# 64-wide attention: two heads of a pair in one tile, scores on the row halves of the array, maxima in a three-bank ring

**Trace summary.** The page is one execution under the profiler, slowest core; times in us unless marked ns, Lnnn a source line. Parts: engine busy times, 40 slices in busy tenths (PEclk is TensorE's granted clock), DMA queues, the critical chain, the costliest instruction groups (busy, mean ns, idle before and its releaser), DMA issues. The chain is left out here.

```text
span 5106.4 us, 44760 instructions
## 1 busy us (share of the span) xinstructions
PE 3492.8 (68%) x13662; PEld 1809.8 (35%) x13757; DVE 2345.5 (46%) x3949; ACT 1231.1 (24%) x1647; POOL 1170.1 (23%) x699
## 2 busy tenths in 40 slices
PE   2442748999999999422445699925885587477497
PEld 1222423333334333111123588822331122122386
DVE  2454434454554545576534111135664585486201
ACT  0212212323323232111211122201321055045132
POOL 1100022444444545300010311132435000100112
PEclk7665868999999999755666799966997699689698
DMA  4120110000000000101220444420001400400244
GB/s 99 32 38 0 37 43 21 25 15 21 15 21 24 12 24 0 33 17 40 28 44 29 171 173 173 170 81 12 21 1 39 50 1 1 66 1 1 75 174 151
DMA packets 131094, 252.68 MB, mean 49 GB/s; under 512 B 28715, under 2 KB 91440, under 8 KB 118048
## 3 DMA queue, kind: packets, MB, share of 16 engines
q1 hardware_dynamic: 110624, 128.81, 10.9%
q0 software_dynamic: 20352, 122.43, 6.3%
HBM read 162.74 MB, written 41.16 MB: 40 GB/s over the span
## 5 line engine op out<-in xcount | busy, mean ns | idle before, releaser
L811 POOL TENSOR_TENSOR l1x_added<-l1x_added,l1x_probs 128x1024 f32<-128x1024 f32 x256 | 606.2, 2368 | 594.0 <-ACT l1x_probs L982 581.8
L888 PE MATMUL l1x_slots<-l1x_Q,l1x_K 128*128 128x512 f32 x1152 | 560.5, 609 | 3.1 <-DMA l1x_Q<-l1x_neg 3.1
L982 ACT ACTIVATE l1x_probs<-l1x_slots 128x1024 f32<-128x1024 f32 x288 | 295.0, 1024 | 758.4 <-PE l1x_slots L888 600.5
L1049 DVE TENSOR_REDUCE l1x_mx_half<-l1x_for_max 128x1 f32<-128x512 f32 x512 | 328.6, 686 | 216.1 <-PE l1x_for_max L861 123.3
L516 DVE TENSOR_REDUCE l3a_halves<-l3a_for_max 128x1 f32<-128x512 f32 x512 | 331.0, 687 | 75.8 <-PE l3a_for_max L368 73.9
L454 ACT ACTIVATE l3a_probs<-l3a_scores 128x1024 f32<-128x1024 f32 x256 | 258.9, 1023 | 342.1 <-PE l3a_scores L406 340.4
L900 PE MATMUL l1x_pv<-l1x_probs,l1x_V 128*64 128x512 f32 x1152 | 317.6, 630 | 1.7
L888 PEld LDWEIGHTS l1x_slots<-l1x_Q,l1x_K 128*128 128x128 f32 x1152 | 215.7, 196 | 234.9 <-issue 225.0
L368 PE MATMUL l3a_for_max<-l3a_KS,l3a_QS 128*128 128x512 bf16 x490 | 219.4, 453 | 87.8 <-DVE l3a_halves L516 44.2
L2068 DVE TENSOR_TENSOR l2f_hh<-l2f_sg,l2f_hid 128x256 f32<-128x256 f32 x184 | 77.6, 421 | 294.5 <-ACT l2f_sg L1966 294.5
L861 PE MATMUL l1x_for_max<-l1x_Kb,l1x_Qb 128*128 128x512 bf16 x466 | 160.9, 410 | 48.8 <-DVE l1x_mx_half L1049 44.6
(11 more groups left out here) (560 smaller groups left out, 5468.7 us busy)
## 6 DMA issues: line engine op xcount, KB each, us to landing
l1x_lT<-l1x_lT_all SPq DMA_DIRECT2D x15, 1024.0 KB
l0x_QS<-l0x_parts SPq DMA_DIRECT2D x24, 256.0 KB
l1x_w<-in_l_qkv SPq DMA_DIRECT2D x16, 384.0 KB, 3.1
l2x_QS<-l2x_parts SPq DMA_DIRECT2D x24, 256.0 KB
l3a_QS<-l3a_parts SPq DMA_DIRECT2D x24, 256.0 KB
l3a_KS<-l3a_parts SPq DMA_DIRECT2D x24, 256.0 KB
slots_in<-zeros POOLq DMA_DIRECT2D x1, 5888.0 KB, 25.2
l2f_xg<-slots_in SPq DMA_DIRECT2D x23, 256.0 KB
```

The costliest lines, as they stand in the source:

```text
L811: ins = nc.gpsimd.tensor_tensor(added[h][:], added[h][:], p, ALU.add)
L888: last = nc.tensor.matmul(out[:, e * HALF:(e + 1) * HALF], K[i][e][:, kt * P:(kt + 1) * P], Q[i][e][:, h * HALF:(h + 1) * HALF], start=Tru ...
L982: nc.scalar.activation(probs[:, (2 * i + n) % PROBS, :, :].rearrange("p e n -> p (e n)"), s2[m % 2], ACT.Exp).then_inc(s["exp_done"], 1)
L1049: ins = nc.vector.tensor_reduce(mx_half[:, j % 2, col:col + 1], for_max[:, k % 2, :], AX.X, ALU.max)
```

**Starting point.**

| | before |
|---|---|
| timed runs | 5102.19, 5104.59, 5109.98 us; median 5104.59 us |
| profiled execution | span 5106.4 us, mean granted TensorE clock 0.816 |
| busy in the span | TensorE 3492.8, VectorE 2345.5, ScalarE 1231.1, GpSimd 1170.1 us |
| layer 1, score products start | 817.3 to 2092.7 us |
| layer 3, score products start | 3547.3 to 3896.7 us |
| layer 1, row maxima on VectorE | 512 reductions of 128 x 512, mean 686 ns |
| layer 1, stretch 650 to 780 us (ahead of the projections) | GpSimd busy 31.38 us, granted clock 0.63 |

**Computes.**

```python
# layer 1; x is the context here, latents the normalised stream
ln = layer_norm(latents, g_l, b_l); xn = layer_norm(x, g_x, b_x)
q = split_heads(ln @ Wq) * 64 ** -0.5
k, v = split_heads(jnp.split(jnp.concatenate([xn, ln], 1) @ Wkv, 2, -1))
sim = jnp.einsum('bhid,bhjd->bhij', q, k)
sim = jnp.where(full_mask[:, None, None, :], sim, max_neg)   # full_mask is true for the stream's keys
out = jnp.einsum('bhij,bhjd->bhid', softmax(sim), v)
return layer_norm(out.reshape(b, m, INNER) @ Wout, g_o, b_o)
# layer 3: the same with q, k = rmsnorm(q, q_gamma) * SCALE, rmsnorm(k, k_gamma), and + b_out without the last norm
```

**Change tried.** The two heads of a pair share one Q, one K and their bf16 copies, head e on partitions 64e to 64e+63. Score products of head e run with a row tile position of 64e, each with 64 rows. The maximum is no longer a row of Q: its negation is split into three bf16 terms, which are placed in rows 64e to 64e+2 of a tile `shift` and added to the scores by a bf16 product with a tile of ones. The mask of the context keys becomes a bias of the exponential, and in the maxima a one-row product into the same bank. The maxima run as steps of two (both heads), in a ring of three PSUM banks that also holds the transpose and the row sums. Evacuations and casts handle both heads in one instruction. In layer 3 the maxima start two items earlier in the unit.

```diff
-    STEPS = 2 * (2 * NT + 2)
+    STEPS = 2 * NT + 2
+    RING = 3
...
-            start = PROJ_AT[-1] + 2
+            start = PROJ_AT[-1] + 2 if rms is None else PROJ_AT[-1]
...
                 sp.wait_ge(s["neg_ready"], n + 1)
                 for e in range(2):
-                    sp.dma_start(Q[i][e][65:66, :], neg[NT * e:NT * e + NT, :]).then_inc(s["max_placed"], 16)
+                    for part in range(3):
+                        row = 64 * e + part
+                        sp.dma_start(shift[i][row:row + 1, :], neg_parts[NT * e:NT * e + NT, part, :]).then_inc(s["max_placed"], 16)
...
-            def max_step(k, i, at):
+            def max_step(k, i, at, u, r):
...
-                if k >= 2:
-                    pe.wait_ge(s["max_done"], at * STEPS + k - 1)
-                if j < 2 * NT:
-                    t, h = divmod(j, 2)
-                    last = nc.tensor.matmul(for_max[:, k % 2, :], Qb[i][e][:, t * P:(t + 1) * P], Kb[i][e][:, h * CH:(h + 1) * CH],
-                                            start=True, stop=True)
+                if t < NT:
+                    pe.wait_ge(s["ring_done"], r * BODY_RING + u + 2)
+                    for e in range(2):
+                        d = slice(64 * e, 64 * e + 64)
+                        last = nc.tensor.matmul(ring[:, (u + e) % RING, :], Qb[i][d, t * P:(t + 1) * P], Kb[i][d, h * CH:(h + 1) * CH],
+                                                start=True, stop=True, tile_position=(64 * e, 0))
...
                         out = slot(m, r)
+                        for e in range(2):
+                            d = slice(64 * e, 64 * e + 64)
+                            nc.tensor.matmul(out[:, e * HALF:(e + 1) * HALF], K[i][d, kt * P:(kt + 1) * P],
+                                             Q[i][d, h * HALF:(h + 1) * HALF], start=True, stop=False, tile_position=(64 * e, 0))
                         if n == 0:
-                            pe.wait_ge(s["max_placed"], at * 32 + 32)
+                            pe.wait_ge(s["max_placed"], at * 96 + 96)
                         for e in range(2):
-                            last = nc.tensor.matmul(out[:, e * HALF:(e + 1) * HALF], K[i][e][:, kt * P:(kt + 1) * P],
-                                                    Q[i][e][:, h * HALF:(h + 1) * HALF], start=True, stop=True)
+                            d = slice(64 * e, 64 * e + 3)
+                            last = nc.tensor.matmul(out[:, e * HALF:(e + 1) * HALF], ones_b[d, :], shift[i][d, h * HALF:(h + 1) * HALF],
+                                                    start=False, stop=True, tile_position=(64 * e, 0))
                         last.then_inc(s["s_ready"], 1)
...
-                    for e in range(2):
-                        r = slice(64 * e, 64 * e + 64)
-                        ins = nc.scalar.activation((Q if kind == "q" else K)[i][e][0:64, lo:lo + n], ps[r, 0:n], ACT.Copy,
-                                                   scale=0.125 if kind == "q" else 1.0)
-                    ins.then_inc(s["full_ready"], 1)
+                    nc.scalar.activation((Q if kind == "q" else K)[i][:, lo:lo + n], ps[:, 0:n], ACT.Copy,
+                                         scale=0.125 if kind == "q" else 1.0).then_inc(s["full_ready"], 1)
...
+                        if n % KT == NT:
+                            pause(act, s["exp_done"], at * ITEMS + n, s["act_passed"])
+                            row = at // PAIRS if isinstance(at, int) else act.snap(at // PAIRS)
+                            ins = nc.scalar.activation(p, s2[m % 2], ACT.Exp, bias=mcol[:, bass.ds(row, 1)])
...
-                nc.vector.tensor_scalar(neg[:], for_max[0:2 * NT, 0, 0:P], -1.0, None, ALU.mult).then_inc(s["neg_ready"], 1)
+                nc.vector.tensor_scalar(neg[:, 0, :], ring[0:2 * NT, u % RING, 0:P], -1.0, None, ALU.mult).then_inc(s["ring_done"], 1)
+                dve.wait_ge(s["ring_done"], done + 1)
+                step = Tally(dve, s["turn_step"], 3, at)
+                step.add(nc.vector.tensor_copy(neg_parts[:, 0, :], neg[:, 0, :]))
+                step.wait()
+                step.add(nc.vector.tensor_tensor(neg[:, 1, :], neg[:, 0, :], neg_parts[:, 0, :], ALU.subtract))
+                step.wait()
+                step.add(nc.vector.tensor_copy(neg_parts[:, 1, :], neg[:, 1, :]))
+                step.wait()
+                nc.vector.tensor_tensor(neg_parts[:, 2, :], neg[:, 1, :], neg_parts[:, 1, :], ALU.subtract).then_inc(s["neg_ready"], 1)
```

More of the change, by code:

```diff
@@ L627, in attention64 @@
         wo = sb("wo", [P, PAIRS, D])
[L629 to L632, removed]
+        Q, K = [sb(f"Q{i}", [P, S]) for i in range(2)], [sb(f"K{i}", [P, KT * P]) for i in range(2)]
+        Qb, Kb = [sb(f"Qb{i}", [P, S], BF16) for i in range(2)], [sb(f"Kb{i}", [P, n_keys], BF16) for i in range(2)]
+        shift = [sb(f"shift{i}", [P, S], BF16) for i in range(2)]
+        ones_b = sb("ones_b", [P, P], BF16)
         V = [sb(f"V{i}", [P, KT, P]) for i in range(2)]
         mx_half, mx_c, mx = sb("mx_half", [P, 2, 2 * NT]), sb("mx_c", [P, 2 * NT]), sb("mx", [P, P])
-        neg = sb("neg", [2 * NT, P])
+        neg, neg_parts = sb("neg", [2 * NT, 2, P]), sb("neg_parts", [2 * NT, 3, P], BF16)
         probs = sb("probs", [P, PROBS, 2, HALF])
@@ L640, in attention64 @@
         OT = [sb(f"OT{h}", [P, HALF]) for h in range(2)]
-        mask_in = sb("mask_in", [1, B * SC], U8)
-        mrow, mrow_b = sb("mrow", [1, B * SC]), sb("mrow_b", [1, B * SC], BF16)
+        mask_in, mask_col = sb("mask_in", [1, B * SC], U8), sb("mask_col", [SC, B], U8)
+        mrow, mcol = sb("mrow", [1, B, 4, SC], BF16), sb("mcol", [P, B])
         ob = sb("ob", [P, D])
@@ L667, in projections, with phase_plan @@
             return [("proj", kind, m + j) for j, kind in enumerate(KINDS)]
-        def phase_plan(m, first, more):
+        def phase_plan(m, u, first, more):
             events = []
-            start = PROJ_AT[-1] + 2
+            start = PROJ_AT[-1] + 2 if rms is None else PROJ_AT[-1]
             per = -(-STEPS // (16 - start))
@@ L676, in phase_plan @@
                 if n == 1 and not first:
-                    events.append(("sums", -1, None))
+                    events.append(("sums", -1, u))
+                    u += 1
                 if n in PROJ_AT and more:
@@ L684, in phase_plan @@
                 if n == KT + 2:
-                    events.append(("sums", 0, None))
+                    events.append(("sums", 0, u))
+                    u += 1
                 if n == KT + 5:
@@ L690, in phase_plan @@
                 step += len(steps)
-                events += [("max", k, None) for k in steps[:per // 2]]
+                for k in steps[:per // 2]:
+                    events.append(("max", k, u))
+                    u += 2
                 events.append(("item", n, m))
                 m += 1
-                events += [("max", k, None) for k in steps[per // 2:]]
+                for k in steps[per // 2:]:
+                    events.append(("max", k, u))
+                    u += 2
                 if n >= 1:
@@ L698, in phase_plan @@
                     assert step == STEPS
-                    events.append(("turn", None, None))
+                    events.append(("turn", None, u))
+                    u += 1
             events.append(("values", ITEMS - 1, None))
             if not more:
[L702 to L708, removed]
+                events += [("sums", 1, u), ("wo", 1, m)]
+                m, u = m + 1, u + 1
+            return events, m, u
+        first_plan, m1, u1 = phase_plan(NPROJ, 2 * STEPS + 1, True, True)
+        plan_a, m2, u2 = phase_plan(m1, u1, False, True)
+        plan_b, m3, u3 = phase_plan(m2, u2, False, True)
         LOOPS = (U - 2) // 2
-        last_plan, m_end = phase_plan(m3, False, False)
-        BODY = m3 - m1
+        last_plan, m_end, u_end = phase_plan(m3, u3, False, False)
+        BODY, BODY_RING = m3 - m1, u3 - u1
         USES = m_end + BODY * (LOOPS - 1)
-        assert BODY % 2 == 0 and U % 2 == 0 and LOOPS >= 1
+        assert BODY % 2 == 0 and BODY_RING % RING == 0 and U % 2 == 0 and LOOPS >= 1
         def phases(eng, run):
@@ L736, in place @@
                 for e in range(2):
[L737 removed]
+                    for part in range(3):
+                        row = 64 * e + part
+                        sp.dma_start(shift[i][row:row + 1, :], neg_parts[NT * e:NT * e + NT, part, :]).then_inc(s["max_placed"], 16)
             sp.dma_start(cx[:], ctx_in.rearrange("(b p) d -> p b d", p=SC)).then_inc(s["c_loaded"], 16)
             sp.dma_start(mask_in[:], mask.rearrange("b n -> (b n)").unsqueeze(0)).then_inc(s["mask_loaded"], 16)
+            sp.dma_start(mask_col[:], mask_t).then_inc(s["mask_loaded"], 16)
             for i in range(2):
                 load_w(i, i)
[L743 to L750 removed]
             def latents(first, first_c):
@@ L755, in latents @@
```

(123 more changed lines are left out.)

31 lines of the change are left out of this document (16 added, 15 removed).

**Estimate beforehand.** The prediction took TensorE to set the pace in the first attention. About 16 us per unit, less shift wait and floors, left 10 to 11: about 165 us, plus 35 in the second attention, giving 4905 us, range 4830 to 5010.

**Effect.** Change in run time: -1.0%.

The changed kernel takes 5054.38 us (median of four runs, 5047.81 to 5061.71) against 5105.98 us before (median of four runs, the three above and one more): a ratio of 0.9896, 95% interval 0.9883 to 0.991, about 1.0% faster. Its profiled execution spans 5048.6 us, 57.8 us less than the one before.

| stretch of the trace | before, us | after, us | difference |
|---|---|---|---|
| start of the program to layer 1's first score | 817.3 | 792.0 | -25.3 |
| the 16 units of layer 1, first to last score | 1275.4 | 1278.0 | +2.6 |
| from there to layer 3's first score | 1454.6 | 1425.0 | -29.6 |
| the 4 units of layer 3 | 349.4 | 339.8 | -9.6 |
| the rest | 1209.7 | 1213.8 | +4.1 |

The account below looks back on a forecast made before the run.

Parts of the forecast that it names:

- gains inside the units: Both attentions: 10 to 11 us per unit, about 165 us over the first's 16 units, about 35 us over the second's four.
- the shorter evacuations and memsets: Outside the units' tile work: said to lie beside the path, with no gain counted for them.
- the issue of six transfers: Negated maxima of a unit: two issues took 1.48 us, so six were to take 4.4 us.
- a wait of about 4 us: Start of each unit: the first shift product should wait about 4 us for the negated maxima.
- five small operations on VectorE: Negated maxima of a unit: five VectorE operations in place of one, with no separate time given.
- The tiles: 18 score tiles per unit: scores 1.91 to about 1.0 us, shift adds 0.25, gaining 0.65 a tile, 11.7 us per unit.
- half of 0.78 us: Nine tiles with maxima: their 0.78 us stretch should halve when paired, gaining 3.5 us per unit.
- case without overlap: Score products: row halves do not overlap, scores keep 1.91 us, shift and transfers add time, about 5330 us; slower had chance 0.10.
- Fewer waits for the maxima: Inside a unit: fewer waits of TensorE for VectorE were to give about 1 us per unit.
- GpSimd's addition as a floor of the tiles: Tiles needing 2.3 us: the 2.37 us addition becomes their floor; with VectorE's reductions in the others, 1 to 2 us more.

**Why the prediction was wrong.**

The forecast was 4905 us from gains inside the units (a unit is the work on one pair of heads); measured were 5054.38 us (5105.98 before, ratio 0.9896). The 16 units of layer 1 took 1278.0 us from first to last score product against 1275.4 us before, where a gain of about 165 us was forecast; the four units of layer 3 gained 9.6 us where 35 were forecast; and about 55 us were gained in the stretches that lead up to the two attentions, where none were forecast. Two errors of opposite sign met.

**The main cause of the measured gain is one that the forecast set aside.** It said that the shorter evacuations and memsets lie beside the path. The memsets did not: ahead of each attention the load of the latents waited in SyncE's queue, which issues transfers in program order, behind 38 memsets and eight mask transfers, and the first projection waited for it. Moving that load ahead in the kernel before, with all memsets kept and nothing else changed, took it from 5110.19 to 5067.86 us, 42 us; the whole change gained 52 us, and the other 10 us were not separated. GpSimd's 31 us of memsets stood in the profile of before, and so did SyncE's wait of 23.4 us for the last of them; what was missed is that an engine whose work nobody needs yet can still hold up a queue that waits for it.

**The main cause of the missing gain is the turn from unit to unit, whose cost was put at half its size.** At the turn the negated maxima of the next unit are split into three terms and placed. The forecast priced the issue of six transfers (4.4 us; measured 4.14 us) and a wait of about 4 us, and took five small operations on VectorE for nothing. They took 5.7 us, because two casts of 16 x 128 elements took 2.35 us each, the length of GpSimd's addition that ran beside them; with no addition running the same cast took 0.215 us. TensorE waited 6.2 us at each turn and then ran at a granted clock of 0.50, 1.2 GHz, so that the row sums and the next query projection (4.80 instead of 3.70 us) took 2.0 us more. With the casts replaced by operations that read PSUM, and the three terms and six transfers kept, the kernel took 4926.11 us. With the maximum kept as one bf16 term, placed by two transfers, it took 4897.41 us, 157 us less than the changed kernel, and layer 1's units 1153.0 us, which is 8.3 us less for each of their 15 turns. Against the kernel before that is 122 us in these units, still short of the 165 us that were forecast. That 4897 us lies so near the forecast of 4905 us is chance, as it holds about 50 us gained ahead of the attentions.

The price could have been read in the trace of the kernel before: there a maximum of two 128 x 16 tiles in SBUF took 0.174 us in its shortest case and 2.36 us in the median, and where the timeline shows one (2.37 us from 1293.79 us) an addition of GpSimd (2.35 us from 1293.77 us) ran beside it.

The Trainium skill, "SBUF — State Buffer", section "Who interferes with whom", says that a cast on VectorE can take the ports that it shares with GpSimd, that an operation with two inputs in SBUF meets GpSimd's reads there too, and that the later of the two is blocked until the other ends. The traces agree: 0.215 us without and 2.35 us beside an addition, and 0.28 us each when the operations read PSUM.

**The tiles came out as said, but smaller.** The two heads overlap on the row halves: the scores went from 1.91 to 1.06 us (forecast 1.0), the added shift pair takes 0.32 us (forecast 0.25), and a plain tile gained 0.53 us where 0.65 was said. A tile with maxima gained 0.87 us where 0.65 and half of 0.78 us were said. Nine of each would make 12.6 us per unit, against 15.2 us forecast; a whole unit gave less. From its first score to the next unit's, one unit took 81.6 us before, 3.0 us of it waits for the maxima, and 73.0 us with one term, 5.0 us of it such waits: without them 78.6 and 68.0 us, a gain of 10.6 us. (The forecast's case without overlap adds up to 5339 and not 5330 us; the halves did overlap.)

**Fewer waits for the maxima was wrong in sign.** The forecast gave 1 us per unit for them; TensorE's wait for them rose from about 3.0 us a unit (41.2 and 4.2 us over 15 units) to 4.9 us. The multiplication by the reciprocal row sums, 0.69 us alone, took up to 2.35 us beside GpSimd's addition and held up the maxima behind it. With the reciprocal left in PSUM it took 0.69 us every time, the wait was 3.6 us, and the kernel took 5022.79 us, 32 us less. Why the wait is still not below that of the kernel before was not tested.

**GpSimd's addition as a floor of the tiles did not show.** The forecast took 1 to 2 us per unit off for it and for VectorE's reductions. A plain tile took 2.39 us and a tile with maxima 2.83 us, the sums of TensorE's own steps, and TensorE's waits over layer 1's units hold none for an addition.

**Taken together** for one unit, which took 81.6 us before and 81.9 us in the changed kernel: 10.6 us gained, less 6.2 us of wait and 2.0 us of slow clock at the turn, less 1.9 us by which the wait for the maxima grew (3.0 to 4.9 us), and less 0.8 us for a score pair right behind that wait (1.85 us, against 1.06 us with one term). That makes 0.3 us more than before, and 0.3 us is what the traces show. The parts are read from the timelines; only the turn and the multiplication had runs of their own.

**What to carry to other kernels.**

A new chain of small operations between two stages is priced by what runs beside it, not by its element count: on VectorE, ask for each operation which inputs lie in SBUF and what GpSimd is doing, and keep an intermediate in PSUM where that is free (here worth 128 us at the turn and 32 us in the middle of the units). A wait of TensorE can cost its length and the slow work behind it, here 6.2 and 2.0 us. And before an engine's work is put down as off the path, look for an in-order queue that waits for it ahead of something that others need.

**What the runs showed of the hardware that was not expected.**

A cast of 16 x 128 elements took 0.215 us alone and 2.35 us beside GpSimd's addition of 2.35 us; a 128 x 512 multiplication with both inputs in SBUF took 0.69 us alone and up to 2.35 us; with one input in PSUM it took 0.686 to 0.689 us in all 32 cases. After 6.2 us of idleness the granted clock was 0.50 over the next 2.7 us.
